# A graph layer's second product, bias and first statistics made inside its message sums, with turns of 32 edge tiles

**Trace summary.** One profiled execution on the slowest core, in us unless ns is written; L12 is line 12 of the kernel. 1 busy time (PEld: TensorE's weight loads), 2 busy tenths in 40 slices (PEclk: granted clock), 3 DMA queues, 4 the chain that ended last, 5 costly groups with the idle time before them and its releaser, 6 DMA issues. The chain is left out here.

```text
span 5591.3 us, 124178 instructions
## 1 busy us (share of the span) xinstructions
PE 4455.4 (80%) x20251; PEld 3685.9 (66%) x20252; DVE 3249.8 (58%) x9076; ACT 963.3 (17%) x1923; POOL 3809.9 (68%) x3839
## 2 busy tenths in 40 slices
PE   6778777887788786788778888878878584799998
PEld 4666666666666664666666666666666584688887
DVE  6555555555555557555555555555555754666665
ACT  3100000000000006300000000000002752666665
POOL 2577777777777770777777777777774275666665
PEclk9766666666666667865666656665666655899999
DMA  5433333333333330333333333333332253344443
GB/s 156 123 108 109 109 108 109 108 108 109 108 108 109 108 108 13 112 109 108 108 109 108 108 109 108 108 109 109 108 108 61 86 140 111 80 69 70 68 69 60
DMA packets 349121, 564.33 MB, mean 101 GB/s; under 512 B 120241, under 2 KB 241457, under 8 KB 348242
## 3 DMA queue, kind: packets, MB, share of 16 engines
q0 software_dynamic: 192624, 455.65, 30.6%
q1 hardware_dynamic: 128706, 85.77, 5.4%
q10 hardware_dynamic: 27168, 17.60, 1.1%
HBM read 479.28 MB, written 79.41 MB: 100 GB/s over the span
## 5 line engine op out<-in xcount | busy, mean ns | idle before, releaser
L767 PE MATMUL c_partial<-c_onehot,c_messages 128*128 128x128 f32 x12240 | 3057.6, 405 | 757.9 <-DMA c_messages<-h,c_indices 484.5
L745 POOL DMA_INDIRECT c_messages<-h,c_indices x3060 | 2899.7, 948 | 956.6 <-issue 872.2
L767 PEld LDWEIGHTS c_partial<-c_onehot,c_messages 128*128 128x128 f32 x12240 | 2466.2, 286 | 1343.6 <-DVE c_onehot L776 813.0
L795 DVE TENSOR_TENSOR sums<-sums,c_partial 128x256 f32 x3132 | 1319.0, 421 | 1690.1 <-PE c_partial L767 1500.5
L776 DVE TENSOR_SCALAR c_onehot<-iota,edge_dst,edge_w 128x128 f32<-128x128 f32 x3138 | 1127.4, 359 | 16.7 <-PEq L100 13.1
L711 ACT ACTIVATE c_indices<-edge_src 128x87 int32 (+1 forms) x36 | 9.7, 275 | 3517.7 <-PE c_partial L767 2810.5
L1692 POOL DMA_INDIRECT out<-ffn_result,ffn_table x204 | 326.8, 1602 | 210.0 <-ACT ffn_result L1822 121.2
L1673 POOL DMA_INDIRECT ffn_rows<-tokens,ffn_table x209 | 216.4, 1035 | 70.5 <-issue 59.2
L1335 POOL DMA_INDIRECT table<-rt_entry,rt_slot x196 | 203.3, 1037 | 66.1 <-issue 57.9
L1741 PE MATMUL ffn_ps<-ffn_w_high,ffn_hT_high 128*128 x816 | 246.4, 302 | 0.0
L1741 PE MATMUL ffn_ps<-ffn_w,ffn_hT_high 128*128 x816 | 228.6, 280 | 0.0
(11 more groups left out here) (184 smaller groups left out, 4023.1 us busy)
## 6 DMA issues: line engine op xcount, KB each, us to landing
c_by_row<-h SPq DMA_DIRECT2D x4608, 1.0 KB
c_by_row<-h ACTq DMA_DIRECT2D x4608, 1.0 KB
c_messages<-h,c_indices POOLq DMA_INDIRECT x3060
pi_x<-in_x SPq DMA_DIRECT2D x14, 896.0 KB
h<-pi_h ACTq DMA_DIRECT2D x14, 896.0 KB
rt_x<-in_x SPq DMA_DIRECT2D x14, 896.0 KB
out<-rt_x SPq DMA_DIRECT2D x14, 896.0 KB
tokens<-rt_tokens SPq DMA_DIRECT2D x14, 896.0 KB
```

The lines of the kernel that those rows point to most:

```text
L745: pool.indirect_dma_start(messages[:, ring_of[p], :], None, source, bass.IndirectOffsetOnAxis(ap=indices[:, u, p:p + 1], axis=0)).then_inc ...
L767: last = pe.matmul(partial[:, p % TURN_BANKS, g * P:(g + 1) * P], rows[:, g * P:(g + 1) * P], onehot[:, p % TURN_BANKS, :], start=True, st ...
L795: dve.tensor_tensor(where, where, partial[:, p % TURN_BANKS, 0:C].rearrange("p (g n) -> p g n", g=CG), ALU.add).then_inc(s_added, 1)
```

**Timings so far.**

- runs: 5596.8 us median of 3 (5592.49 to 5596.8)
- profiled execution: 5592.98 us, of which the span in the profile is 5591.3 us
- busy over the span: PE 4455.4 us (80%), PEld 3685.9 (66%), DVE 3249.8 (58%), ACT 963.3 (17%), POOL 3809.9 (68%)
- mean granted TensorE clock: 0.704 of full speed
- message sums, layer 1 and layer 2: from 193 to 2117 us, and from 2351 to 4276 us

**Task.**

```
h   = relu(x @ w1 + b1)
msg = edge_weight[:, None] * h[src]
agg = segment_sum(msg, dst)
z   = agg @ w2 + b2
out = relu(bn(z, g, b))            # bn: mean and variance over all nodes
```

**Change tried.**

`normalize_sums` no longer makes the product for all nodes. The product, the bias and the first statistics of 256 nodes at a time are made inside `sum_by_turns`, one chunk in each turn: PE makes chunk i-1 in turn i, between tiles 19 and 20, with four plain f32 matmuls (128x128 by 128x256, without the split into parts); DVE takes its bn_stats ahead of tile 24's sum; ACT adds the bias and writes z over `sums`. The last 212 nodes stay in `normalize_sums`. The mean of the statistics gets b2 added afterwards, since they are now taken ahead of the bias.

For this a turn is 32 tiles, and a layer has 49 turns. POOL gathers 31 tiles of a turn, each into a slot of its own. The 32nd tile is fetched by row, 64 rows over SP's queue and 64 over ACT's. Indices are copied by halves (16 and 15 tiles), one turn ahead, each half as soon as PE has multiplied the tiles of the former turn that used it; POOL waits only for these copies. ACT does in a turn, in this order: 64 row DMAs, the column of indices for the next turn, the first half's copy, the bias of the chunk, the second half's copy. There are 4 banks of partial sums and 8 one-hots.

w2 and the five columns are loaded ahead, at the end of SP's work in `project_input`, and in `project_hidden` ahead of its stores. `plan_tiles` also sets `wide` if a tile's first node is lower than the place that the chunk made by then has reached, and in that case the older `sum_messages` takes all tiles. In `route_tokens` one small buffer becomes part of another.

```diff
-STEP_ROOM = EDGE_ROWS + LEAD
-TURN = 87
-BY_ROW = (70, 86)
-TURN_RING = 17
-TURN_BANKS = 3
-TURN_CHECK = 5
+STEP_ROOM = EDGE_ROWS + 2 * LEAD
+TURN = 32
+FETCHED = TURN - 1
+HALVES = ((0, 16), (16, FETCHED))
+TURN_BANKS = 4
+TURN_ONEHOTS = 8
 TURNS = -(-EDGE_TILES // TURN)
-ROW_SEMS = 4
+SHARE = P // 2
 ROW_BATCH = 16
+ALL_ROUNDS = EDGE_ROWS // RING
+Z_COLS = 256
+Z_CHUNKS = TURNS
+Z_REST = NODES - (Z_CHUNKS - 1) * Z_COLS
...
@@ plan_tiles @@
+            pool.iota(due_i[:], [[P * Z_COLS // TURN, K]], base=-Z_AT * Z_COLS // TURN,
+                      channel_multiplier=Z_COLS // TURN).then_inc(s_iota, 1)
...
+            link(dve.tensor_scalar(due[:], due_i[:], float((Z_CHUNKS - 1) * Z_COLS), None, ALU.min))
+            link(dve.tensor_tensor(late[:], first_dst[:], due[:], ALU.is_lt))
...
+            link(dve.tensor_tensor(late[:], late[:], exceeds[:], ALU.add))
+            dve.tensor_reduce(exceeding[:], late[:], mybir.AxisListType.X, ALU.add).then_inc(s_exceeding, 1)
...
+def load_layer(nc, sp, d, t, layer, loaded):
+    sp.dma_start(t["w2"][:], d[layer + "_w2"].rearrange("(k p) c -> p k c", p=P)).then_inc(loaded, 16)
+    columns = (layer + "_b2", layer + "_g", layer + "_b", BATCH_NORM[layer] + "_g", BATCH_NORM[layer] + "_b")
+    with nc.allow_non_contiguous_dma(reason="256 words, one for each channel"):
+        for n, name in enumerate(columns):
+            sp.dma_start(t["columns"][:, n, :], d[name].rearrange("(k p) -> p k", p=P)).then_inc(loaded, 16)
...
@@ sum_by_turns, as it is after (removed lines left out) @@
 def sum_by_turns(nc, d, t, source, name):
     with phase(nc, name) as (sb, ps, sem, ctx):
+        messages = sb("messages", [P, TURN, C], F32)
+        indices = sb("indices", [P, TURN], I32)
+        onehot = sb("onehot", [P, TURN_ONEHOTS, P], F32)
         partial = ps("partial", [P, TURN_BANKS, 512], F32)
+        z = ps("z", [P, CG, Z_COLS], F32)
+        def fetch_column(eng, b, turn):
+            with nc.allow_non_contiguous_dma(reason="one word of each partition"):
+                eng.dma_start(row_index[0:1, b, :],
+                              t["edge_src"][b * SHARE:(b + 1) * SHARE, bass.ds(turn * TURN + FETCHED, 1)]
+                              ).then_inc(s_column[b], 16)
         def fetch_rows(eng, regs, b, turn):
+            gate(eng, s_column[b], turn * 16 + 16, passed)
+            for first in range(0, SHARE, ROW_BATCH):
                 eng.load(regs, row_index[0:1, b, first:first + ROW_BATCH])
                 for n in range(ROW_BATCH):
                     node = eng.snap(regs[n], min_val=0, max_val=NODES_PAD - 1)
+                    row = b * SHARE + first + n
+                    eng.dma_start(messages[row:row + 1, FETCHED, :], source[bass.ds(node, 1), :]
+                                  ).then_inc(s_row[b], 16)
+            fetch_column(eng, b, turn + 1)
         @block.sync
         def _(sp):
+            fetch_column(sp, 0, 0)
+            with sp.Fori(0, TURNS) as i:
+                gate(sp, s_multiplied, (i + 1) * TURN, passed)
+                fetch_rows(sp, regs, 0, i)
+            sp.wait_ge(s_column[0], 16 * (TURNS + 1))
             sp.wait_ge(s_added, TURN_BANKS + TURNS * TURN)
         @block.scalar
         def _(act):
+            def copy_indices(turn, first, end):
+                act.activation(indices[:, first:end], t["edge_src"][:, bass.ds(turn * TURN + first, end - first)],
                                ACT.Copy).then_inc(s_index, 1)
+            for first, end in HALVES:
+                copy_indices(0, first, end)
+            fetch_column(act, 1, 0)
+            def add_bias(chunk):
+                gate(act, s_z_stats, CG + (chunk + 1) * CG, passed)
+                for co in range(CG):
+                    act.activation(sums[:, co, bass.ds(chunk * Z_COLS, Z_COLS)], z[:, co, :], ACT.Identity,
+                                   bias=t["columns"][:, 0, co:co + 1]).then_inc(s_z_biased, 1)
+            def turn_of(i, with_chunk):
+                gate(act, s_multiplied, (i + 1) * TURN, passed)
+                fetch_rows(act, regs, 1, i)
+                for first, end in HALVES:
+                    gate(act, s_multiplied, (i + 1) * TURN + end, passed)
+                    copy_indices(i + 1, first, end)
+                    if first == 0 and with_chunk:
+                        add_bias(i - 1)
+            turn_of(0, False)
+            with act.Fori(1, TURNS) as i:
+                turn_of(i, True)
+            act.wait_ge(s_column[1], 16 * (TURNS + 1))
         @block.gpsimd
         def _(pool):
+            with pool.Fori(0, TURNS) as i:
+                for half, (first, end) in enumerate(HALVES):
+                    gate(pool, s_index, i * 2 + half + 1, passed)
+                    for k in range(first, end):
+                        pool.indirect_dma_start(messages[:, k, :], None, source,
+                                                bass.IndirectOffsetOnAxis(ap=indices[:, k:k + 1], axis=0)
+                                                ).then_inc(s_message[k], 16)
         @block.tensor
         def _(pe):
+            def product_of(chunk, turn):
+                pe.wait_ge(s_added, TURN_BANKS + Z_AT + turn * TURN)
+                if not isinstance(turn, int):
+                    pe.wait_ge(s_z_stats, CG + chunk * CG)
+                    pe.wait_ge(s_z_biased, CG + chunk * CG)
+                for co in range(CG):
+                    for k in range(CG):
+                        last = pe.matmul(z[:, co, :], t["w2"][:, k, co * P:(co + 1) * P],
+                                         sums[:, k, bass.ds(chunk * Z_COLS, Z_COLS)],
+                                         start=(k == 0), stop=(k == CG - 1))
+                last.then_inc(s_z, 1)
+            def turn_of(i, with_chunk):
+                for k in range(TURN):
+                    n = i * TURN + k
+                    if k == Z_PRODUCT and with_chunk:
+                        product_of(i - 1, i)
                     pe.wait_ge(s_onehot, n + 1)
                     pe.wait_ge(s_added, n + 1)
+                    if k == FETCHED:
+                        for b in range(2):
+                            pe.wait_ge(s_row[b], i * (16 * SHARE) + 16 * SHARE)
                     else:
+                        pe.wait_ge(s_message[k], i * 16 + 16)
                     for g in range(CG):
+                        last = pe.matmul(partial[:, k % TURN_BANKS, g * P:(g + 1) * P],
+                                         messages[:, k, g * P:(g + 1) * P], onehot[:, k % TURN_ONEHOTS, :],
                                          start=True, stop=True)
                     last.then_inc(s_multiplied, 1)
+            pe.sem_inc(s_multiplied, TURN)
+            pe.sem_inc(s_z_stats, CG)
+            pe.sem_inc(s_z_biased, CG)
+            turn_of(0, False)
+            with pe.Fori(1, TURNS) as i:
+                turn_of(i, True)
         @block.vector
         def _(dve):
                 return dve.tensor_scalar(onehot[:, slot, :], t["iota"][:], t["edge_dst"][:, bass.ds(step, 1)],
                                          t["edge_w"][:, bass.ds(step, 1)], ALU.is_equal, ALU.mult)
+            def statistics(chunk):
+                gate(dve, s_z, chunk + 1, passed)
+                for co in range(CG):
+                    dve.bn_stats(t["z_stats"][:, co, bass.ds(chunk, 1), :].rearrange("p a s -> p (a s)"),
+                                 z[:, co, :]).then_inc(s_z_stats, 1)
+            def turn_of(i, with_chunk):
+                for k in range(TURN):
+                    n = i * TURN + k
+                    if k == Z_STATS and with_chunk:
+                        statistics(i - 1)
+                    if k % 4 == 0:
+                        dve.load(regs, t["step_nodes"][0:1, bass.ds(n, 4)])
                         nodes = [dve.snap(r, min_val=0, max_val=NODES_PAD - 1) for r in regs]
+                    where = sums[:, :, bass.ds(nodes[k % 4], P)]
                     dve.wait_ge(s_multiplied, TURN + n + 1)
                     dve.wait_ge(s_added, TURN_BANKS + n)
                     dve.tensor_tensor(where, where,
+                                      partial[:, k % TURN_BANKS, 0:C].rearrange("p (g n) -> p g n", g=CG),
                                       ALU.add).then_inc(s_added, 1)
+                    build(k % TURN_ONEHOTS, n + TURN_ONEHOTS).then_inc(s_onehot, 1)
+            dve.sem_inc(s_added, TURN_BANKS)
+            for k in range(TURN_ONEHOTS):
+                build(k, k).then_inc(s_onehot, 1)
+            turn_of(0, False)
+            with dve.Fori(1, TURNS) as i:
+                turn_of(i, True)
+            dve.wait_ge(s_z_stats, CG * TURNS)
@@ normalize_sums, added lines @@
+        z = ps("z", [P, CG, Z_COLS], F32)
+        rest = (Z_CHUNKS - 1) * Z_COLS
+                    body(i * U + u, (i * U + u) * COLS, COLS)
+            body(CHUNKS, CHUNKS * COLS, REST)
+            for co in range(CG):
+                for k in range(CG):
```

(96 more changed lines are left out.)

209 lines of the change are left out of this document (38 added, 171 removed).

**Predicted.** POOL's gather beat was taken to bound the message sums, with POOL standing still in the stage behind. Fewer gathers 27.5 plus that stage 156.0 make 183.5 us off 5592.98: 5409.5, said as 5411, range 5398 to 5515.

**Effect.** The edit saved 3.1% of the run time.

The changed kernel takes 5421.6 us (median of four runs, 5417.2 to 5423.2), before 5594.7 us in the same comparison (5587.1 to 5596.8): ratio 0.9692, 95% interval 0.9676 to 0.9707. Faster by 173 us, where 183.5 were worked out and 5411 was said. The profiled execution has a span of 5420.2 us, 171.1 less than before's 5591.3.

The account below looks back on a forecast made before the run.

Parts of the forecast that it names:

- Fewer gathers: In the message sums, 1519 gathers a layer instead of 1530, at 1.252 us each: 13.8 us a layer, 27.5 in both.
- The stage behind: In `normalize_sums` behind the sums, 88.2 us shrinks to 10.4 us; gain 77.8 and 78.2 us, together 156.0.
- The chunk hidden: Inside a turn, PE's 3.6 us chunk is made up about ten tiles later, under POOL's beat: cost 0.
- rival 2: PE becomes the bound in the sums at 1.19 us a tile: 284 us more, 5695; chance 6%.
- The new wait: POOL's wait for ACT's index copy: ACT about 1.1 us early, cost 0; each us beyond costs 98 us.
- Rival 1: ACT's way sets the turn: a 3 us loop jump costs 108 to 245 us; put at 90, 5500; chance 27%.
- The jump: Jump to a new loop trip costs an engine 0 to about 3 us; taken as 0 for ACT's new body.
- The edits at no cost: Early loads in `project_input` and `project_hidden` hidden, else 4.8 us once; small `plan_tiles` operations 1 us at most.
- The sum: Whole kernel: 27.5 + 156.0 = 183.5 us off the profiled 5592.98, giving 5409.5; said as 5411.

Follow-up runs that it names:

- two_turns: The changed kernel with ACT's and DVE's loops holding two turns in a trip, same work: 5430.0 us, ratio 0.9703 to before.

**Why the prediction was right, step by step.**

**Fewer gathers: right.** 12.8 and 13.1 us where 13.8 were forecast; the beat is 1.253 us instead of 1.252.

**The stage behind: right.** 9.3 us instead of 10.4. The aggregation of 294 values took 1.48 us (forecast 1.5), the eight matmuls 3.2 (3.1). The gain is 158.2 us, 2.2 more than forecast.

**The chunk hidden: right, and by more than forecast.** The 3.6 us were a chunk at the low clock; in the trace it is 1.9 to 3.6. PE made it up within two to six tiles (three in the row shown), not ten, because the tiles behind it ran at 0.45 to 0.60 us, where the prediction had 0.90 from a row at a clock of 0.57. The run with four chunks shows that rival 2 (PE bound at 1.19 us a tile) read a waiting PE's records as its need.

**The new wait: no cost, right; margin and price were mis-sized.** The margin is 2.2 us, not 1.1: the rows took 29.5 us, not 30.6, and a gather started as little as 0.82 us behind the copy, not 1.15. The price of a us beyond it is 48 to 51 us, not 98. In the prediction's "49 turns, two layers" the wait was taken as paid in each turn, though the chain that it had written down reaches over two. Rival 1's jump would have cost far less than 108 to 245 us, as far as is known: in `two_turns` it puts ACT's rows off by 2.2 us, about the margin, and the sums lost 8.6 us. There it comes in every second turn; a jump like it in every turn was not run.

**The jump: right.** Bodies of 204 to 218 recorded instructions jump in 0.2 us or less on ACT, SP and DVE; DVE's hole of 3.77 us is gone (its longest wait of that kind in the sums is 1.1 us), and comes back with 428. The Trainium skill, page "Runtime: NRT & Kernel Launch", section "Instruction fetch mechanics", says that a taken branch out of the two blocks of 256 instructions at hand waits for a fetch. The traces agree in kind, with 2.4 to 3.1 us for ACT's body of 434 and 0.19 for 218, and with ten times the packets of the instruction queue; where between 244 and 400 recorded instructions the price sets in, no run here shows. It isn't the same for every engine: PE's body of 534 in the kernel before has no such hole, its next instructions come 0.3 us or less behind the jump's start.

**The edits at no cost: right, as far as one trace of each tells.** The stretch ahead of layer 1 is 1.5 us shorter, and `project_hidden` 0.2 us longer.

**The sum: 10 us too low.** Two terms were missing. One is shown in place but not in cause: the end of the sums, 2.6 and 2.5 us. In layer 1 all other engines are through 6.8 us behind the last gather's end; POOL's drain (the instruction that closes its program in the stage; the trace has it, the views leave it out) ends 8.89 us behind it, and the barrier waits for POOL. Before, this drain ended 6.20 and 6.28 us behind, and DVE was through at 5.9 and 6.3. The last packet of POOL's DMA queue had landed by 2.5 and 2.8 us before, by 3.4 and 3.5 after, so the drain doesn't end with the data. It is 8.89 us or more without the chunk as well, so it comes with the turns; it was not tried what in them sets it. The other is 9 us in the last stages, whose code is but for one buffer the same. From barrier to barrier (the whole stages, where the table cuts at ACT's table load) `route_tokens` took 325.9 us in before's profile, `run_experts` 835.4; in the twelve profiles of the changed kernel and its variants they took 325.9 to 331.2 and 838 to 844.5, with 325.9 and 843.4 in the one that has `normalize_sums` as before. Among themselves these twelve differ by 5 and 6.5 us in the same code, so much of the 9 us may be spread between executions. But all twelve take longer in `run_experts` than the one profile of before; whether the change adds some us there is open.

**What to carry to other kernels.**

Work that needs only finished parts of an accumulation can go into the loop that makes it, if one engine's beat sets that loop: find the beat, and sum each other engine's turn against it at the clock that it has when it is late. For a new wait, write down the whole loop of who waits for whom and count how many turns it spans: a delay is paid once for each time round, not once a turn. And keep a loop's body short where the jump lies on such a loop: here bodies of up to 244 recorded instructions jumped at almost no cost, and those of 400 and more on ACT, SP and DVE did not.

**Not expected of the hardware.**

- POOL's drain ended 6.2 to 6.3 us behind its last gather in the old turns, 8.9 to 9.3 us in the turns of 32, and 8.6 us where the last turn is in a code of its own; in the turns of 32 it sets the barrier at the end of the sums.
- PE's granted clock over the sums rose from 0.72 to 0.80 when each turn got some 5 us more of matmuls (7.8 us in place of 2.7, means of the chunks), and three more chunks a turn cost nothing that can be measured.
